# Squares of the keys taken apart from the copy, their sums moved ahead of the moments, and the addition of 1e-6 moved to GpSimd

### Which function is being tuned?

```python
def step(S, kvq):
    k_t, v_t, q_t = kvq
    k_norm = k_t / (jnp.linalg.norm(k_t, axis=-1, keepdims=True) + 1e-06)
    retrieved = jnp.einsum('bnij,bnj->bni', S, k_norm)
    delta = v_t - retrieved
    S_new = jnp.tanh(S + jnp.einsum('bni,bnj->bnij', delta, k_norm))
    Sq = jnp.einsum('bnij,bnj->bni', S_new, q_t).reshape(B_, n)
    out = Sq * jax.nn.silu(Sq)
    return (S_new, out)
```

### Which lines change?

The squares of the keys become a function of their own on ScalarE with a semaphore of their own, issued before ScalarE waits for the product with the queries. VectorE sums them right after its first key product of the turn, ahead of the moments; before, it did so after the second key product. The addition of 1e-6 to the norm moves from VectorE to GpSimd, with a constant tile of 65 columns and a wait on the power before it. VectorE waits for the copy of keys, values and queries only before the reciprocal.

```diff
--- before.py
+++ after.py
@@ -386,6 +386,7 @@
         minus = m.sb("minus", [P, 2])
         shift = m.sb("shift", [P, 2])
         half = m.sb("half", [P, U])
+        tiny = m.sb("tiny", [P, U])
         stats = m.sb("stats", [P, 2, 6])
         mv = m.sb("mv", [P, 2, 2])
         rstd = m.sb("rstd", [P, 2])
@@ -431,6 +432,7 @@
         xT_copied = m.sem("xT_copied")
         kvq_done = m.sem("kvq_done")
         kvq_copied = m.sem("kvq_copied")
+        ksq_done = m.sem("ksq_done")
         ss_done = m.sem("ss_done")
         nrm_done = m.sem("nrm_done")
         pre_done = [m.sem(f"pre_done{g}") for g in range(2)]
@@ -474,7 +476,7 @@
             sp.wait_ge(row_copied, 1)
             sp.dma_start(row_dram.unsqueeze(0), row[:, :]).then_inc(row_out, 16)
             sp.wait_ge(row_out, 16)
-            sp.wait_ge(consts, 7)
+            sp.wait_ge(consts, 8)
             for b in range(2):
                 sp.dma_start(kvq[b][0:NBLK, :, U - 1, :],
                              row_dram.rearrange("(c b j) -> b c j", c=3, j=BW)).then_inc(row_in, 16)
@@ -500,15 +502,17 @@
             nc.gpsimd.memset(eps[:, :], EPS).then_inc(consts, 1)
             nc.gpsimd.memset(minus[:, :], -1.0).then_inc(consts, 1)
             nc.gpsimd.memset(half[:, :], 0.5).then_inc(consts, 1)
+            nc.gpsimd.memset(tiny[:, :], 1e-6).then_inc(consts, 1)
             nc.gpsimd.memset(ident[:, :], 0.0).then_inc(consts, 1)
             for b in range(2):
                 nc.gpsimd.memset(kvq[b][:, :, U - 1, :], 0.0).then_inc(consts, 1)
-            pool.wait_ge(consts, 7)
+            pool.wait_ge(consts, 8)
             nc.gpsimd.affine_select(out=ident[:, :], in_=ident[:, :], compare_op=ALU.not_equal, fill=1.0,
                                     base=0, pattern=[[-1, P]], channel_multiplier=1).then_inc(ident_done, 1)
             nc.gpsimd.memset(zero_rows[:, :], 0.0).then_inc(zero_ready, 1)
             rstd_steps = Steps(pool, m.sem("pool_rstd"), 2)
             out_steps = Steps(pool, m.sem("pool_out"), 2)
+            norm_steps = Steps(pool, m.sem("pool_norm"), 1)
 
             def root(k):
 
@@ -524,7 +528,9 @@
             def norm(n):
 
                 pool.wait_ge(ss_done, n + 1)
-                nc.gpsimd.tensor_tensor(nrm[:, :], ss[:, :], half[:, :], ALU.pow).then_inc(nrm_done, 1)
+                norm_steps.round(n)
+                norm_steps.then_wait(nc.gpsimd.tensor_tensor(nrm[:, :], ss[:, :], half[:, :], ALU.pow))
+                nc.gpsimd.tensor_tensor(nrm[:, :], nrm[:, :], tiny[:, :], ALU.add).then_inc(nrm_done, 1)
 
             def gate(n, b):
 
@@ -634,12 +640,15 @@
                                                 scale=rstd[:, s:s + 1])
                 last.then_inc(xn_done, 1)
 
-            def copy_kvq(k, b):
+            def square_k(k):
                 act.wait_ge(kvq_done, k + 1)
                 for s in range(2):
-                    nc.scalar.activation(
+                    last = nc.scalar.activation(
                         ksq[:, s * NBLK:(s + 1) * NBLK, :].rearrange("p u j -> p (u j)"), ps_kvq[:, s, 0, :],
                         ACT.Square)
+                last.then_inc(ksq_done, 1)
+
+            def copy_kvq(k, b):
                 for s in range(2):
                     last = nc.scalar.activation(
                         kvq[b][:, :, s * NBLK:(s + 1) * NBLK, :].rearrange("p c u j -> p c (u j)"),
@@ -663,10 +672,10 @@
 
             def turn(n, b):
                 if exists(n + 1):
+                    act.wait_ge(ss_done, n + 1)
+                    square_k(n + 2)
                     if not isinstance(n, int) or n > 0:
                         act.wait_ge(q_product[1], n)
-                    else:
-                        act.wait_ge(ss_done, 1)
                     copy_kvq(n + 2, 1 - b)
                 if exists(n + 3, NB):
                     normalise(n + 3, tiles_of(n + 3))
@@ -688,6 +697,7 @@
             act.sem_inc(kvq_copied, 1)
             copy_xT(1)
             normalise(2, tiles_of(2))
+            square_k(1)
             copy_kvq(1, 0)
             copy_xT(2)
             all_turns(act, turn)
@@ -696,7 +706,7 @@
         def _(dve):
             stat_steps = Steps(dve, m.sem("dve_stat"), 1)
             cls_squared = m.sem("dve_cls_squared")
-            kn_steps = Steps(dve, m.sem("dve_kn"), 3)
+            kn_steps = Steps(dve, m.sem("dve_kn"), 2)
             change_steps = [Steps(dve, m.sem(f"dve_change{g}"), 2) for g in range(2)]
 
             def moments(k, tiles):
@@ -706,21 +716,21 @@
                     dve.wait_ge(rstd_done, k)
                 for s in range(2):
                     last = nc.vector.bn_stats(stats[:, s, :], tiles(s))
-                stat_steps.then_wait(last, (consts, 7))
+                stat_steps.then_wait(last, (consts, 8))
                 for s in range(2):
                     last = nc.vector.bn_aggr(mv[:, s, :], stats[:, s, :])
                 last.then_inc(var_done, 1)
 
             def sums(n, b):
 
-                dve.wait_ge(kvq_copied, n + 2)
+                dve.wait_ge(ksq_done, n + 1)
                 nc.vector.tensor_reduce(ss[:, :], ksq[:, :, :], axis=AX.X, op=ALU.add).then_inc(ss_done, 1)
 
             def unit(n, b):
 
                 kn_steps.round(n)
                 dve.wait_ge(nrm_done, n + 1)
-                kn_steps.then_wait(nc.vector.tensor_scalar(nrm[:, :], nrm[:, :], 1e-6, None, ALU.add))
+                dve.wait_ge(kvq_copied, n + 2)
                 kn_steps.then_wait(nc.vector.reciprocal(rn[:, :], nrm[:, :]))
                 kn_steps.then_wait(nc.vector.tensor_tensor(kn[b][:, :, :], kvq[b][:, 0], over(rn[:, :], 2, BW),
                                                            ALU.mult))
@@ -762,14 +772,14 @@
                 later = exists(n) and not (isinstance(n, int) and n == 0)
                 if later:
                     multiply_k(n, b, 0)
+                if exists(n + 1):
+                    sums(n + 1, 1 - b)
                 if exists(n + 3, NB):
                     moments(n + 3, tiles_of(n + 3))
                 if exists(n - 1):
                     multiply_q(n - 1, 1 - b, 1)
                 if later:
                     multiply_k(n, b, 1)
-                if exists(n + 1):
-                    sums(n + 1, 1 - b)
                 if exists(n):
                     change(n, b, 0)
                     change(n, b, 1)
@@ -777,7 +787,7 @@
                 if exists(n + 1):
                     unit(n + 1, 1 - b)
 
-            dve.wait_ge(consts, 7)
+            dve.wait_ge(consts, 8)
             for k in range(3):
                 moments(k, tiles_of(k))
             dve.wait_ge(row_in, 32)
```

### Where does the old version spend its time?

How to read it: one execution, slowest core, us unless ns; L and a number is a source line. 1 busy time by engine, 2 the same in 40 slices (tenths; PEclk the granted TensorE clock), 3 DMA queues, 4 the chain that set the end, 5 groups by cost and what they waited for, 6 DMA issues and landing times. The chain is left out here.

```text
span 2648.3 us, 38354 instructions
## 1 busy us (share of the span) xinstructions
PE 2239.6 (85%) x11782; PEld 1785.1 (67%) x11782; DVE 1771.2 (67%) x3885; ACT 995.6 (38%) x2572; POOL 896.3 (34%) x1491
## 2 busy tenths in 40 slices
PE   6966898886678999999999999985978989986665
PEld 4645677665567888888888888874856666653343
DVE  4864999994543555555555454574648888878997
ACT  1113333332222333323223232322536667654555
POOL 2556888882270000000000000073554444422222
PEclk9988999996599999999999999997979999998988
DMA  2113000001024322333345455232000000000000
GB/s 56 57 43 159 0 0 0 0 1 42 22 102 162 136 104 100 149 122 126 140 159 192 168 185 182 77 100 82 24 3 8 4 6 4 6 19 26 18 18 16
DMA packets 60873, 186.57 MB, mean 70 GB/s; under 512 B 8878, under 2 KB 47343, under 8 KB 54272
## 3 DMA queue, kind: packets, MB, share of 16 engines
q1 hardware_dynamic: 43648, 158.32, 16.6%
q0 software_dynamic: 6272, 16.85, 2.0%
q10 hardware_dynamic: 10880, 10.49, 1.1%
HBM read 150.43 MB, written 35.21 MB: 70 GB/s over the span
## 5 line engine op out<-in xcount | busy, mean ns | idle before, releaser
L1235 PE MATMUL ex_ps_up<-ex_xT,ex_wt 128*128 128x256 f32 x2560 | 573.0, 380 | 12.2 <-DMA ex_b<-experts_b_dram 12.1
L1235 PEld LDWEIGHTS ex_ps_up<-ex_xT,ex_wt 128*128 128x128 f32 x2560 | 481.4, 190 | 84.2 <-issue 18.9
L1207 POOL DMA_INDIRECT ex_routed<-ys_dram,place x66 | 66.5, 1008 | 936.7 <-DMA ys_dram<-ex_yrow 916.9
L1323 DVE SCALAR_TENSOR_TENSOR ex_gl<-ex_ps_up,ex_wt,ex_x 128x256 f32<-128x256 f32 x320 | 140.0, 479 | 263.3 <-ACT ex_x L1276 263.3
L1235 PE MATMUL ex_ps_up<-ex_xT,shared_w 128*128 128x256 f32 x1088 | 245.3, 382 | 4.1 <-DVE ex_glc L1327 3.4
L1276 ACT ACTIVATE ex_x<-ex_ps_up,ex_wt 128x256 f32<-128x256 f32 x320 | 134.4, 471 | 274.9 <-PE ex_ps_up L1235 274.9
L1281 ACT ACTIVATE ex_th<-ex_glc 128x256 f32<-128x256 f32 x228 | 95.0, 416 | 360.5 <-DVE ex_glc L1327 360.5
L1235 PEld LDWEIGHTS ex_ps_up<-ex_xT,shared_w 128*128 128x128 f32 x1088 | 207.2, 192 | 33.4 <-issue 4.5
L527 POOL TENSOR_TENSOR rec_nrm<-rec_ss,rec_half 128x65 f32<-128x65 f32 x16 | 172.5, 10783 | 16.5 <-DVE rec_ss L717 16.5
L587 PE MATMUL rec_ps_sk<-rec_T,rec_ident 128*128 128x264 f32 (+1 forms) x480 | 134.0, 441 | 50.6 <-DVE rec_T L733 50.5
L1330 DVE SCALAR_TENSOR_TENSOR ex_gate<-ex_th,ex_glc 128x256 f32<-128x256 f32 x228 | 97.0, 425 | 110.1 <-ACT ex_th L1281 110.1
(11 more groups left out here) (282 smaller groups left out, 4609.4 us busy)
## 6 DMA issues: line engine op xcount, KB each, us to landing
ex_wt<-experts_dram SPq DMA_DIRECT2D x40, 2568.0 KB, 9.2
xs_dram<-rec_zero_rows SPq DMA_DIRECT2D x10, 1024.0 KB, 12.2
ex_xrow<-xs_dram SPq DMA_DIRECT2D x40, 256.0 KB, 3.0
ys_dram<-ex_yrow ACTq DMA_DIRECT2D x40, 256.0 KB, 3.0
ex_b<-experts_b_dram SPq DMA_DIRECT2D x41, 128.0 KB, 3.1
tok_xa<-tok_x_dram SPq DMA_DIRECT2D x16, 260.0 KB
tok_xr<-tok_xr_dram SPq DMA_DIRECT2D x16, 256.0 KB, 2.8
out_dram<-ff_res SPq DMA_DIRECT2D x32, 128.0 KB, 1.7
```

Of the source, the lines that this page charges most:

```text
L1235: last = nc.tensor.matmul(ps_up[h % 2][:, w, k, :], w13[t.w][:, c, w, k, h * P:(h + 1) * P], xT[t.b][:, c, :], start=c == 0, stop=c == 1)
L1323: last = nc.vector.scalar_tensor_tensor(gl[:, k, :], ps_up[h % 2][:, 0, k, :], b13[t.w][:, h, 0, k:k + 1], x3[:, k, :], ALU.add, ALU.mult)
```

### How fast was the old version?

| what | us |
| --- | --- |
| median of 3 runs (2643.5 to 2650.08) | 2647.74 |
| the profiled execution, its own time | 2650.1 |
| its span in the profile | 2648.3 |
| VectorE busy, share of the span | 1771.2 (67%) |
| GpSimd busy, share of the span | 896.3 (34%) |
| ScalarE busy, share of the span | 995.6 (38%) |
| the 16 powers of the norm (line 527), sum | 172.5 |
| first and last start of these powers | 212.6 and 574.0 |

### Faster or slower?

New time over old: 1.0036, so close to no change.

The kernel after takes 2656.23 us (median of 8 runs, 2651.2 to 2661.6) against 2647.95 us for the kernel before (8 runs): a ratio of 1.0036, 95% interval 1.0025 to 1.0048. By the medians it is slower by about 8 us. The profiled execution after took 2655.8 us, its span is 2653.9 us. VectorE's busy time fell from 1771.2 to 1756.0 us, so the loss is not work of VectorE. It lies in the recurrence, whose last gate on GpSimd ends at 631.8 us after and at 622.7 us before, counted from the start of each span; what follows the recurrence was not longer after.

A forecast was written before the change was run, and what follows sets the result against it. The prediction took a GpSimd and VectorE loop of 24.66 us a turn as the bound. The moved addition costs about 0.2 us over some 14 turns, so 2647.7 + 3 = 2650 us, range 2632 to 2676.

The forecast's parts named there:

- a loop through GpSimd and VectorE: In the middle of the recurrence no engine is full; this loop sets the pace, 24.66 us between powers.
- The price of the addition: Between power and reciprocal: VectorE saves 0.23 us, GpSimd gains about 0.4, so each turn grows by about 0.2 us.
- The step that failed: VectorE's turn in the recurrence: early squares and sums take nothing off the loop; their 0.68 us only move within it.
- The way to a real loss: GpSimd's deviation steps are held by one VectorE operation more, 2.4 us in most turns, about 2680 us; slower had 0.30.
- The way to a gain: Shifted GpSimd and VectorE operations miss each other; 1.04 us wait and 0.23 us vanish, 18 us, 2630 us; faster had 0.28.
- The likeliest case: The whole kernel's time stays within 0.3% of the kernel before; chance 0.42.

### Why the range held and the cause was another

The main cause is this: moving the sums ahead of the moments closed a new loop between VectorE and TensorE, and TensorE's lower clock makes that loop longer than the old one. The squares come from the projection, the last work of TensorE's turn; the sums now stand ahead of VectorE's second key product, and that product starts TensorE's second group of key sums, with the transposes and the projection behind it. VectorE's wait for the squares, 1.2 or 1.7 us, puts that product off, so TensorE idles 3.4 us after its first group. Its granted clock falls to 0.50, the second group takes 5.41 or 6.65 us where it takes 3.72 at the full clock, the projection and the squares come later, and VectorE waits again. Nine turns of the recurrence take 230.89 us in place of 223.54. When the sums read squares that were ready (those of the image before), nine turns took 223.64 us; when TensorE was kept busy with five spare matmuls in the gap, 223.42 us. Either cut alone took the whole loss away. The same matmuls in the kernel before changed nothing (223.55 us), though the second group had the lower clock there too, in seven of nine turns: the clock costs time only where the squares, and so the next turn, hang on it.

- The prediction took a loop through GpSimd and VectorE for what bounds the kernel before, and that was read rightly. A power of 10.78 us starts when VectorE's product of delta and keys releases GpSimd's last step of the deviation, and VectorE waits 1.04 us for the norm. With the addition alone moved, two turns took 50.00 us against 49.67.
- The price of the addition was right: forecast at 0.4 us on GpSimd against 0.23 on VectorE, measured 0.08 (the gap behind the power) + 0.32. But in these turns of the kernel after it is hardly on the path: with the early sums and the addition back on VectorE, nine turns took 230.81 us against 230.89. Where VectorE's query product is still running, the addition takes 0.66 us (at 441.91), held like the other small steps.
- The step that failed is that the earlier sums change nothing on the loop because their 0.68 us only move within VectorE's turn. I asked whether the power waits for the sums, which it doesn't, and not whether the sums would wait for the squares in the new place. Before, ScalarE took the squares 4.0 to 5.9 us after it was free, when the product with the queries released it, and nobody waited for them; that hid how late the projection ends. The rows for it were there: TensorE's projection in the kernel before ends at 417.2 us, and VectorE's first key product at 417.8. The slack was about 0.6 us, with ScalarE's 0.66 us of squares still to come, so that a first wait of some 0.1 to 0.3 us could be estimated ahead. In the profile after, the wait grew from 0 over 0.79 and 1.23 to 1.72 us in four successive turns.
- The way to a real loss was seen in GpSimd's steps of the deviation being held by one VectorE operation more, 2.4 us in most turns, for 2680 us in all. It showed half of itself. Two steps more were held (1.99 and 2.24 us where before they took 0.20), but the deviation also began earlier in the turn: the gate's product took 2.15 us in place of 3.15, the addition to H, most of it beside VectorE's sums and moments, 1.27 in place of 3.08, and the copy of the class output 0.18 in place of 2.02. The deviation still ended with the same VectorE product, so the 2680 us was too much.
- The way to a gain, to 2630 us, asked that the operations of the two engines miss each other and VectorE's wait for the norm vanish. The first came about: VectorE's second key product takes 2.28 us in place of 3.36. The second did not: the wait is 1.11 us in one turn and 0.21 in the next, and with TensorE kept busy it was 1.4 us. What was gained went into the waits for the squares and for TensorE.
- So 2656.23 us lies in the range of 2632 to 2676, and the forecast of 2650 had the direction, but by luck: its 3 us were to come from the addition, and in the profile the 7.35 us that nine turns lost come with the early sums. The likeliest case, within 0.3%, was missed by little (0.36%, with an interval from 0.25 to 0.48).

GpSimd's holds fit the Trainium skill, GPSIMD Engine Reference, section 8, Key points: it shares its SBUF interfaces with VectorE, with contention when a VectorE instruction has two SBUF inputs. In this case a step over 2 columns took 0.20 us free and 1.67 us when VectorE's product of delta and keys ran, and ended within 0.05 us of that product.

Left open: why four of twelve executions with the early sums alone kept a mean clock of 0.936 and took 2642 to 2646 us. That a rhythm which starts in time sustains itself by the loop above is a guess; no profile of such an execution was taken. The other eight lost some 4.5 us against the kernel before, not 8. So how much of the kernel's loss needs the addition beside the early sums, to keep every execution in the slow rhythm or outside these nine turns, is not shown.

### What carries over to other kernels?

Before a consumer is moved earlier in an engine's list, look up when its producer's producer ends, not when the producer ran: a producer that waited for something else hides how late it could be ready. A wait put between two pieces of work that feed TensorE can cost more than its own length where, as here, the granted clock is low after the idle time and TensorE's later work feeds that wait; a few spare matmuls in the gap are a cheap test of this, in the kernel before as well as after. And where two loops of similar length run side by side (24.8 us a turn before and, at the full clock, an estimated 24.97 - (5.41 - 3.72) = 23.3 us here), a change of one order can make the other one the slower.

### What did the runs show of the hardware?

An idle time of 3.4 us on TensorE, within a kernel that keeps it busy otherwise, was followed in each of the nine turns after by a slow group of sums (5.41 to 6.67 us), at a granted clock of 0.50 where a row gives it. Shorter idle times went both ways: after 2.75 us the same group took 3.72 us in one turn of the kernel before, 5.41 in another and 6.72 in a third, and after 3.13 us, with the sums on older squares, 3.72, 5.41 and 6.68. The length of the idle time alone does not tell, and what else decides is not shown. Five matmuls of no use (2.32 us a turn) made the kernel after faster by some 10 us. In the kernel after a GpSimd operation over two columns ended within 0.1 us of the VectorE product that ran beside it, and the next one with the next product (1.99 and 2.24 us in a row, 0.20 free). The reverse also shows: VectorE's second key product took 3.36 us beside GpSimd's addition to H and copy of the class output before, and 2.28 us after, where both had ended.
